# Output projection: the FFN's 32 matmuls ahead of the attention's 16 in each tile

### What is the reference?

```python
xn = _layernorm(x, axis=-1)
x = x + _L0_attn_ref(xn, ...) + _L0_ffn_ref(xn, ...)

# attention (16 heads): phi(t) = t + 1 where t > 0, else exp(t)
q, k, v = phi(xn @ Wq.T + bq), phi(xn @ Wk.T + bk), xn @ Wv.T + bv
kv = einsum('bhnd,bhnm->bhdm', k, v)
normalizer = maximum(einsum('bhnd,bhd->bhn', q, k.sum(axis=2)), EPS)
out = einsum('bhnd,bhdm->bhnm', q, kv) / normalizer[..., None]
return out @ Wo.T + bo

# FFN: 8 trees of 255 nodes; only the nodes on the path that the signs choose count
logits = xn @ W_in.T + b_in
masked = silu(logits) * path_mask(logits > 0)
out = masked @ W_out.T
```

### Which lines change?

In every tile the FFN's matmuls come first and open the PSUM accumulation, and the attention's come last and close it. The semaphore `t_oa`, which the attention's matmuls signalled, is gone; the second loading of `s_wo` waits for `t_o`, the end of the tile. The last tile, done in two halves, has the same new order in each half.

```diff
-        G.wait_ge(t_oa, 4 * NG)
+        G.wait_ge(t_o, 4 * NG)
         for c in range(8):
             load_chunk(s_wo, wo_d, d_wo, c, 1024)
...
         def out_attn(g, i_, slot, halves):
...
-                                 start=(j == 0), stop=False)
+                                 start=False, stop=(j == 7))
...
         def out_ffn(g, i_, slot, halves):
...
-                                 start=False, stop=(n == 15))
+                                 start=(n == 0), stop=False)
...
                 if 4 * g + i_ < NT - 1:
-                    out_attn(g, i_, slot, (0, 1)).then_inc(t_oa, 1)
                     if g == 0 and i_ == 0:
                         T.wait_ge(d_wout[0], 16)
-                    out_ffn(g, i_, slot, (0, 1)).then_inc(t_o, 1)
+                    out_ffn(g, i_, slot, (0, 1))
+                    out_attn(g, i_, slot, (0, 1)).then_inc(t_o, 1)
                 else:
                     for half in range(2):
-                        out_attn(g, i_, slot, (half,))
-                        out_ffn(g, i_, slot, (half,)).then_inc(t_o, 1)
+                        out_ffn(g, i_, slot, (half,))
+                        out_attn(g, i_, slot, (half,)).then_inc(t_o, 1)
```

More of the change, by code:

```diff
@@ L242, in build_nc @@
     g_zero = sem("g_zero")
-    t_q, t_n, t_l, t_c, t_oa, t_o = (sem(n) for n in ("t_q", "t_n", "t_l", "t_c", "t_oa", "t_o"))
+    t_q, t_n, t_l, t_c, t_o = (sem(n) for n in ("t_q", "t_n", "t_l", "t_c", "t_o"))
     a_q, a_nl, a_rn, a_silu = sem("a_q"), sem("a_nl"), sem("a_rn"), sem("a_silu")
```

### Where does the old version spend its time?

One profiled execution on the slowest core, in us unless ns is written; L12 is line 12 of the kernel. 1 busy time (PEld: TensorE's weight loads), 2 busy tenths in 40 slices (PEclk: granted clock), 3 DMA queues, 4 the chain that ended last, 5 costly groups with the idle time before them and its releaser, 6 DMA issues.

```text
span 940.5 us, 12971 instructions; the slowest of 8 cores (936.9 to 940.5 us)
## 1 busy us (share of the span) xinstructions
PE 925.0 (98%) x4828; PEld 422.6 (45%) x4828; DVE 413.6 (44%) x621; ACT 263.4 (28%) x392; POOL 37.1 (4%) x69
## 2 busy tenths in 40 slices
PE   6999999999999999999999999999999999999998
PEld 4444444444444444444444444444444444444443
DVE  4545666655557126414711551371147126414711
ACT  2343333444344014202410430263034004202400
POOL 4000100100001000000000000100000000000000
PEclk9999999999999999999999999999999999999999
DMA  9968888898458332131413222840314133132311
GB/s 176 202 100 158 166 153 141 150 154 156 100 101 152 95 112 75 27 112 68 101 45 112 71 53 90 179 101 24 102 56 101 67 98 92 25 106 74 101 45 68
DMA packets 62925, 96.64 MB, mean 103 GB/s; under 512 B 31632, under 2 KB 31760, under 8 KB 62864
## 3 DMA queue, kind: packets, MB, share of 16 engines
q1 hardware_dynamic: 52528, 76.90, 30.7%
q0 software_dynamic: 10192, 18.88, 13.9%
q10 hardware_dynamic: 144, 0.03, 0.0%
HBM read 88.98 MB, written 18.87 MB: 115 GB/s over the span
## 4 chain that ended last, share of the span: by engine, by line
PE 94%; DMA 3%; DVE 1%; issue 1%; ACT 1%; DVEq 0%; ACTq 0%; SPq 0%; POOLq 0%
PE p L984 24%; PE p L950 23%; PE p L766 21%; PE p L921 12%; PE p L971 12%; DMA s_xnt<-s_xn 2%; PE p L784 1%; DMA s_kvw<-wkt 1%; PE p L798 1%; DMA s_wq<-x 1%; PE p L940 0%; PE p L960 0%; ACT s_xnt L409 0%; PE p L758 0%; ACT s_wo L423 0%
## 5 line engine op out<-in xcount | busy, mean ns | idle before, releaser
L766 PE MATMUL p<-s_kvw,s_xnt 128*128 128x512 bf16 x1024 | 229.5, 381 | 5.8 <-DMA s_kvw<-wkt 2.3
L984 PE MATMUL p<-s_kvw,s_msk 128*128 128x512 bf16 x1024 | 226.4, 379 | 0.0
L950 PE MATMUL p<-s_xnt,s_win 128*128 128x512 bf16 x1024 | 225.8, 379 | 0.0
L699 DVE TENSOR_TENSOR s_x<-p,s_x 128x1024 f32<-128x1024 f32 x31 | 37.9, 1224 | 281.7 <-PE p L984 281.7
L766 PEld LDWEIGHTS p<-s_kvw,s_xnt 128*128 128x128 bf16 x1024 | 98.6, 98 | 126.4 <-issue 12.4
L950 PEld LDWEIGHTS p<-s_xnt,s_win 128*128 128x128 bf16 x1024 | 99.7, 98 | 122.1 <-issue 3.0
L984 PEld LDWEIGHTS p<-s_kvw,s_msk 128*128 128x128 bf16 x1024 | 100.2, 98 | 120.8
L475 ACT ACTIVATE s_phi<-p,s_bcol 128x512 bf16<-128x512 f32 x64 | 44.0, 687 | 347.2 <-PE p L921 347.2
L971 PE MATMUL p<-s_wo,s_phi 128*128 128x512 bf16 x512 | 115.9, 379 | 0.0
L921 PE MATMUL p<-s_xnt,s_wq 128*128 128x512 bf16 x512 | 112.2, 379 | 0.0
L971 PEld LDWEIGHTS p<-s_wo,s_phi 128*128 128x128 bf16 x512 | 50.1, 98 | 60.4
(11 more groups left out here) (88 smaller groups left out, 382.4 us busy)
## 6 DMA issues: line engine op xcount, KB each, us to landing
s_x<-x SPq DMA_DIRECT2D x60, 512.0 KB, 4.2
y<-s_x SPq DMA_DIRECT2D x31, 512.0 KB, 2.6
s_xnt<-nrm SPq DMA_DIRECT2D x28, 256.0 KB, 6.3
s_wo<-wot POOLq DMA_DIRECT2D x16, 256.0 KB, 6.9
s_win<-wint POOLq DMA_DIRECT2D x16, 256.0 KB, 5.5
s_msk<-nrm SPq DMA_DIRECT2D x14, 256.0 KB, 4.3
s_rn<-nrm SPq DMA_DIRECT2D x14, 256.0 KB, 7.6
s_wq<-x SPq DMA_DIRECT2D x4, 512.0 KB, 8.3
```

The source lines that it names most:

```text
L699: V.tensor_tensor(s_x[buf_x(s)], pp[slot], s_x[buf_x(s)], ALU.add).then_inc(v_y, 1)
L766: i = T.matmul(pp[slot][:, 512 * half:512 * (half + 1)], s_xnt[g][:, 512 * c + 128 * q:512 * c + 128 * (q + 1)], s_w[:, 1024 * c + 512 * h ...
L950: i = T.matmul(pp[slot][:, 512 * ab:512 * (ab + 1)], s_win[:, 2048 * c + c0:2048 * c + c0 + 128], s_xnt[g][:, 512 * c:512 * (c + 1)], star ...
L984: i = T.matmul(pp[slot][:, 512 * half:512 * (half + 1)], s_msk[:, 512 * n + 128 * i_:512 * n + 128 * (i_ + 1)], s_wout[:, 1024 * n + 512 * ...
```

### How fast was the old version?

| | |
|---|---|
| time, median of 3 runs | 941.17 us (940.72 to 941.47) |
| the profiled execution's own time | 941.62 us |
| its span on the slowest core | 940.5 us |
| TensorE busy (PE) | 925.0 us, 98% |
| VectorE busy (DVE) | 413.6 us, 44% |
| ScalarE busy (ACT) | 263.4 us, 28% |
| L984, the FFN's output matmuls | 1024, 226.4 us, idle before 0.0 us |
| L971, the attention's output matmuls | 512, 115.9 us, idle before 0.0 us |

### What was predicted before the run?

TensorE, busy in 98% of the span, was taken as the bound. To 941.2 us the late loading of s_wo added 1.0 us and group 0 some 0.4 us, giving 942.6 us, range 940.9 to 944.4.

### Did it help?

Run time went up by 0.52%.

The kernel became slower: 945.98 us, median of five runs, against 941.14 us. The ratio is 1.0052, with a 95% interval of 1.004 to 1.0064, so 4.8 us.

The account below looks back on a forecast made before the run.

Parts of the forecast that it names:

- TensorE was the bound and the order could hardly gain: Whole kernel: TensorE busy in 98% of the span, waiting for nothing in the output stage; chance of faster 0.05.
- the masks come in time: Ordinary group's output: last mask done at 389.54, wanted after 28 matmuls at 393.8, so no danger.
- the weights for the last matmuls of group 0's first tile would be tight: Group 0: last FFN weights wanted 3.5 us earlier, at 309.4; DMA quiet after about 308.9; 0 to 0.6 us lost.
- TensorE would stand 1.5 us for `s_wo`: Second s_wo loading, group 4's first product: 6.9 us later, less 3.9 slack, less 1.5 given back.
- The give-back: Second s_wo loading: one load of x now runs ahead of it and gives back some 1.5 us.
- The way to end slower that the prediction named: Load of x gives nothing back, weights land at 618, group 0 loses 0.6 us: 3.1 us, so 944.3 us.
- the loss is the wait, less the half microsecond of another wait that it hides: Group 4: of the 1.5 us wait, the 0.51 us wait for ScalarE's logarithm is hidden, leaving 1.0 us.

### Why was the prediction wrong?

The main cause of the slowdown is the one named in advance: the second loading of Wo into `s_wo`, which had started when the attention matmuls of group 3's last tile were done, now starts when that whole tile is done. With that wait alone made later, and every matmul in its old place, the kernel lost 0.39% (0.26 to 0.52%), where the change costs 0.52%. With the loading put back to its old place, under the new order, group 4 took 88.39 us again on all cores, as before, and 0.16% was left. What failed was the price of that wait: group 4 was to lose 1.0 us and lost 2.9 us by the median of the cores. 942.6 us were forecast, within 940.9 to 944.4, and 945.98 were measured. What is left of the miss is not taken apart core by core: in the profiled execution, the fastest of the five, group 4 is 0.9 to 4.0 us longer than before and group 0 up to 2.0 us longer than the 84.7 us of an undelayed core.

**That TensorE was the bound and the order could hardly gain: right.** With the first tile of group 0 and the last of group 3 in the old order and 30 tiles in the new one, the ratio was 1.0006 (0.9997 to 1.0015).

**That the masks come in time: right.** In group 1 of the changed kernel (core 5) the FFN's matmuls start at 386.80 us and the last mask is ready at 388.61; 25 matmuls and more run without a wait.

**That the weights for the last matmuls of group 0's first tile would be tight, 0 to 0.6 us lost: right in kind, too small.** The waits were 0 to 1.2 us in the profiled execution of the changed kernel, 0 to 1.4 us with the early loading of `s_wo` restored, and up to 2.5 us in another execution. Putting this tile back too, beside the last of group 3, took the ratio from 1.0016 to 1.0006, about 1 us, with intervals that overlap.

**That TensorE would stand 1.5 us for `s_wo` (6.9 us of delay, less 3.9 of slack, less 1.5 that a load of x running ahead would give back): too little.** It stood 1.8 to 3.3 us. Two terms were off, and their errors partly cancelled. These are lines of core 1, the core that the forecast was read from, in the kernel before (timeline, and the view of line 348, the loading):

```profile
606.95 0.33 SPq L282 DMA_DIRECT2D s_x<-x  x1
...
L348 POOL DMA_DIRECT2D s_wo<-wot x8: 548/562/593, 590.9 to 594.6; - x8
DMA to landing us min/median/max: 5.2/12.5/15.7
```

and in the changed kernel:

```profile
605.86 0.34 SPq L282 DMA_DIRECT2D s_x<-x  x1
616.69 0.59 PE L798 MATMUL p<-s_wo,s_xn 128*128 128x512 bf16 x2 [2.09 <-DMA s_wo<-wot]
...
L348 POOL DMA_DIRECT2D s_wo<-wot x8: 548/563/597, 597.4 to 601.0; - x8
DMA to landing us min/median/max: 5.4/10.5/15.5
```

Before, the last of the eight loads landed at 594.6 + 15.7 = 610.3 us; the traffic that ended at 611.1 was a load of x, issued at 606.95. So the slack on this core was 4.7 us. The give-back did not come: from the first issue to the last landing the loading took 19.4 us before and 19.2 us in the changed kernel, and by the median over the cores 19.4 and 19.5 us. One load of x did run ahead, but the next one, issued at 605.86 us, now lay inside the loading; that this is why nothing was gained is read from the order of the transfers and was not tried. With these terms 6.9 - 4.7 - 0.2 = 2.0 us, and 2.1 were measured on this core. Other cores had less slack or more, 2.6 to 7.4 us in the kernel before, and the kernel's time is that of its slowest core. The way to end slower that the prediction named, at 944.3 us, had nothing given back either; what it lacked is the next term.

**That the loss is the wait, less the half microsecond of another wait that it hides: this step failed.** It counted idle time only, and put the work behind the wait at its old pace. Group 4 multiplies the new `s_wo` in pairs of matmuls with other work between them. Behind the wait, five of eight cores found their clock at 0.50 instead of 1.00, and the stretch from the first pair to the second took 5.9 to 6.0 us there, against 4.31 us where the clock stayed up: 1.7 us more. Hidden was 0.99 us and not 0.51, since that stretch had taken 5.30 us in the kernel before, wait and issue around it included. So group 4 grew by wait - 0.99 + 1.7 where the clock fell: 2.8 - 0.99 + 1.7 = 3.5 us on core 0, where 91.91 - 88.39 = 3.52 us were measured. The forecast had 1.0 us for this term; the median over the cores was 2.9 us and the worst 4.0 us.

That the clock is a cost of its own, an experiment shows: with group 0's first tile as before, ten extra matmuls whose result is overwritten, put into the wait, kept the clock at 1.00 on all eight cores, group 4's median fell from 92.2 to 90.5 us, and the kernel took 944.7 instead of 946.8 us, though TensorE did more work. The same ten matmuls with group 0 left as the change made it gave no faster kernel (945.8 us). In the one execution of it that was profiled, group 0 had become 1.3 us longer; that this hid the gain in its other runs is likely and not shown.

The Trainium skill (TensorE: Matmul & The Clock Gate, Part 1) says that the array's clock has a full and a half level, and that how busy the array has recently been chooses between them. The traces agree: 1.00 before the wait, 0.50 behind it on most cores, 1.00 throughout where the wait was filled.

### What carries over to other kernels?

When two groups of matmuls change places, look past the operands to what the finished group releases: a buffer's refill that had 4.7 us of slack on one core, and 2.6 to 7.4 us over all of them, was moved by 6.9 us, and this one wait, 32 matmuls later, was the bulk of the cost. Take the slack from the landing of the transfer itself, since the end of the traffic can be another transfer's, and from all cores, because the slowest one sets the time. Price a new wait of TensorE not by its idle time alone; if the granted clock falls behind it, the work after it costs as well, here 1.7 us on top of 2 to 3 us of waiting.

### What did the runs show of the hardware?

The fall of the clock is not decided by the length of the wait alone. Single waits of 2.1 and 2.2 us were followed by 0.50 on two cores of the changed kernel, while a third core waited 2.7 us and kept 1.00; in the experiments one core kept 1.00 after 3.0 us. Two cores that waited 3.9 and 3.2 us lost more than the rest: 7.1 and 7.3 us from the first pair of products to the second, against 5.6 to 6.0 us on the other cores whose clock fell; but another core that waited 3.9 us took 5.6 us.

The same loading takes a different time on each core: the eight transfers into `s_wo` needed 16.7 to 21.4 us from the first issue to the last landing on the eight cores of one execution of the kernel before, and 18.9 to 20.4 us in the changed kernel. The first product of group 4 began 19.8 to 21.3 us after the group's start in that execution of the changed kernel, and up to 22.7 us in one with the same loading and ten extra matmuls, where 17.9 us would have been without a wait.
